# Similarity and convolution reordered with the token norm inside them; attention with eight buffers of shifted scores

## The diff under test

Attention: eight buffers of shifted scores in place of four; TensorE issues the scores of four units ahead before, and not after, it waits for exponentials and transposes; VectorE copies its transpose two units later, and two of its per-image steps move one unit later. Similarity: rewritten without a loop register. TensorE reads the channels where they lie, from the lower 64 partitions for one image and from a copy that GpSimd makes in the upper 64 for the other; ScalarE builds the diagonals and squares the products; VectorE multiplies once instead of twice; products run two groups ahead; the norm of each group and the weight preparation run inside, and the norm stage is gone. Convolution: three PSUM banks for the outputs in place of two, a norm bank each for the last two groups, another order on VectorE, the weight preparation in step 1 (ScalarE) and 2 (VectorE) in place of 7 and 8, and only the borders of the images cleared.

```diff
@@ -446,6 +446,7 @@
     def __init__(self, eps, banks):
         super().__init__(eps, True, banks[0])
         self.banks = banks
+        self.prior = [max((h for h in range(g) if banks[h] == banks[g]), default=None) for g in range(GROUPS)]
...
     def turned(self, g):
-        return ps[0:C, self.banks[g % len(self.banks)], :]
+        return ps[0:C, self.banks[g], :]
     def turn(self, pe, g):
-        if g >= len(self.banks):
-            pe.wait_ge(g_copied, g + (self.n0 + 1 - len(self.banks)))
+        if self.prior[g] is not None:
+            pe.wait_ge(g_copied, self.n0 + self.prior[g] + 1)
...
-    prob = sq[:, :, :].rearrange("p t c -> p (t c)").rearrange("p (b a n) -> p b a n", b=4, a=2)
+    prob = [v.rearrange("p t c -> p (t c)").rearrange("p (b a n) -> p b a n", b=4, a=2)[:, b, :, :]
+            for v in (sq[:, :, :], xn_tok[:, :, :]) for b in range(4)]
+    RING = len(prob)
...
-    O_HEADS, O_NORM, O_ADD = 12, 15, 19
+    O_HEADS, O_NORM, O_ADD = 13, 16, 19
...
             def step(i, k):
                 if k % 2:
                     return
+                if (unit := units(k, i, 0)) is not None:
+                    pe.wait_ge(shifted, unit[0] + 2)
+                scores(k, i)
                 if units(k, i, -LAG) is not None:
                     for copied in (pt_dve, pt_act):
                         pe.wait_ge(copied, i * (STEP // 2) + ((k - LAG) // 2 + 1))
...
-                                                           prob[:, (k + u) % SB, a, m * P:(m + 1) * P], idn[:, :])
+                                                           prob[(k + u) % RING][:, a, m * P:(m + 1) * P], idn[:, :])
                         last.then_inc(pt_ps, 1)
-                scores(k, i)
                 if (unit := units(k, i, -LAG)) is not None:
...
                 if (unit := units(k, i, 0)) is not None:
                     nt, hp = unit[1] // 4, unit[1] % 4
-                    if units(k, i, -SB) is not None:
-                        dve.wait_ge(pt_ps, unit[0] + (1 - SB))
+                    if units(k, i, -RING) is not None:
+                        dve.wait_ge(pt_ps, unit[0] + (1 - RING))
...
-                            out=prob[:, k % SB, a, :], in0=ps[:, k % SB, a * N:(a + 1) * N],
+                            out=prob[k % RING][:, a, :], in0=ps[:, k % SB, a * N:(a + 1) * N],
...
-                if (unit := units(k, i, -3)) is not None and k % 2:
+                if (unit := units(k, i, -5)) is not None and k % 2:
                     dve.wait_ge(pt_ps, unit[0] + 1)
-                    nc.vector.tensor_copy(prob_t[:, (k - 3) % 4, :], ps[:, 4, :]).then_inc(pt_dve, 1)
+                    nc.vector.tensor_copy(prob_t[:, (k - 5) % 4, :], ps[:, 4, :]).then_inc(pt_dve, 1)
...
 def similarity():
...
+    x_two = sbl("x2_two", [P, 2, GTOK])
...
+    tx = sbl("tx", [P, 2, TPG, C])
     dots = sbl("dots", [P, TPG, N])
-    inv = sbl("inv_norms", [P, 2, TPG, N])
+    dots_sq = sbl("dots_sq", [P, 2, TPG, N])
+    inv = sbl("inv_norms", [P, TPG, N])
...
+    norm = GroupNormInPlace(1e-5, [5] * 5 + [0, 1, 2])
+    PREPARE = (1, 2)
+    firsts = [slice(0, TPG), slice(TPG, NT)]
...
+            prepare_experts(F2, sp=sp)
+        @block.gpsimd
+        def _(pool):
+            def double(g):
+                nc.gpsimd.tensor_copy(x_two[C:P, g % 2, :],
+                                      xn_ch[0:C, g * GTOK:(g + 1) * GTOK]).then_inc(x_doubled, 1)
+            double(0)
+            double(1)
+            for s in range(STEPS):
+                if s + 2 < GROUPS:
+                    pool.wait_ge(dot_ps, s + 1)
+                    if s >= 3:
+                        norm.powered(pool, s - 3)
+                    double(s + 2)
+                if 0 <= s - 2 < GROUPS:
+                    pool.wait_ge(x_doubled, min(s + 3, GROUPS))
+                    norm.power(pool, s - 2)
...
+            def diagonal(g):
+                if g >= 2:
+                    act.wait_ge(inv_ps, g - 1)
+                act.wait_ge(inverted, 2 if g == 0 else 3)
+                for t in range(TPG):
+                    n = g * TPG + t
+                    last = nc.scalar.activation(diag[:, g % 2, t, :], idn[:, :], ACT.Copy,
+                                                scale=inv_sq[:, n:n + 1])
+                last.then_inc(diag_ready, 1)
+            def square_dots(g):
+                act.wait_ge(dot_ps, g + 1)
+                if g >= 1:
+                    act.wait_ge(relu_square, 2 * g)
+                nc.scalar.activation(dots[:, :, :], ps[:, g % 2 * 2:g % 2 * 2 + 2, :].rearrange(
+                    "p b (t n) -> p (b t) n", n=N), ACT.Relu).then_inc(relu_square, 1)
+                if g >= 2:
+                    act.wait_ge(o_ps, g - 1)
+                act.wait_ge(relu_square, 2 * g + 1)
+                nc.scalar.activation(dots_sq[:, g % 2, :, :], dots[:, :, :], ACT.Square).then_inc(relu_square, 1)
+            def mapped(g):
+                act.wait_ge(tx_ps, g + 1)
+                nc.scalar.copy(tx[:, g % 2, :, :], ps[:, 6, 0:TPG * C].rearrange("p (t c) -> p t c", t=TPG)
+                               ).then_inc(tx_copied, 1)
+            for tiles in firsts:
+                nc.scalar.activation(sq[:, tiles, :], xn_tok[:, tiles, :], ACT.Square).then_inc(squared, 1)
+            diagonal(0)
+            square_dots(0)
+            mapped(0)
+            diagonal(1)
+            for s in range(STEPS + 1):
+                if 0 <= s - 1 < GROUPS:
+                    act.wait_ge(o_ps, s)
                     nc.scalar.copy(o_ch[:, :], ps[:, 7, 0:N]).then_inc(o_copied, 1)
...
+                if s + 1 < GROUPS:
+                    square_dots(s + 1)
+                if s + 2 < GROUPS:
+                    diagonal(s + 2)
+                if s + 1 < GROUPS:
+                    mapped(s + 1)
+                if 0 <= s - 3 < GROUPS:
+                    norm.copy(act, s - 3)
+                if 0 <= s - 1 < GROUPS:
+                    norm.square(act, s - 1)
+                if s in PREPARE:
+                    for n in range(CHUNKS):
+                        if n * 2 // CHUNKS == PREPARE.index(s):
+                            split_weights(chunks_of(F2), (None, act, None), only=n)
+                if s == PREPARE[-1]:
+                    cast_small(act, None, False)
...
+            def products(g):
+                cols = slice(g * GTOK, (g + 1) * GTOK)
+                x_one = xn_ch[0:C, cols]
+                pe.wait_ge(x_doubled, g + 1)
+                if g >= 2:
+                    pe.wait_ge(relu_square, 2 * (g - 2) + 1)
+                for j in range(2):
+                    nc.tensor.matmul(ps[:, g % 2 * 2, j * N:(j + 1) * N], x_one[:, j * P:(j + 1) * P],
+                                     x_one[:, 0:N], start=True, stop=True)
+                    last = nc.tensor.matmul(ps[:, g % 2 * 2 + 1, j * N:(j + 1) * N],
+                                            x_two[C:P, g % 2, N + j * P:N + (j + 1) * P],
+                                            x_two[C:P, g % 2, N:2 * N], start=True, stop=True)
+                last.then_inc(dot_ps, 1)
...
+            def inverse(g):
+                pe.wait_ge(diag_ready, g + 1)
+                if g >= 1:
+                    pe.wait_ge(inv_taken, g)
+                nc.tensor.matmul(ps[:, 4, :], ones[:, :], diag[:, g % 2, :, :].rearrange("p t n -> p (t n)"),
+                                 start=True, stop=True).then_inc(inv_ps, 1)
...
+                    last = nc.tensor.matmul(ps[:, 6, t * C:(t + 1) * C],
+                                            xn_ch[:, g * GTOK + t * P:g * GTOK + (t + 1) * P],
+                                            map_w[:, :], start=True, stop=True)
+                last.then_inc(tx_ps, 1)
+            def turn(g):
+                pe.wait_ge(o_copied, g + 1)
+                if g >= 1:
+                    pe.wait_ge(added_o, g)
+                for j in range(2):
+                    last = nc.tensor.transpose(ps[:, 7, N + j * P:N + (j + 1) * P],
+                                               o_ch[:, j * P:(j + 1) * P], idn[:, :])
+                last.then_inc(ot_ps, 1)
+            def out(g):
+                pe.wait_ge(tx_copied, g + 1)
+                pe.wait_ge(sim, g + 1)
+                pe.sem_inc(pe_passed, 1)
+                for j in range(2):
+                    for b in range(2):
+                        last = nc.tensor.matmul(ps[b * C:(b + 1) * C, 7, 0:N], tx[:, g % 2, 2 * b + j, :],
+                                                dots_sq[:, g % 2, 2 * b + j, :], start=(j == 0), stop=(j == 1),
+                                                skip_group_check=True)
+                last.then_inc(o_ps, 1)
+            products(0)
+            products(1)
+            inverse(0)
             pe.wait_ge(loaded["l2"], want["l2"])
...
+            mapped(0)
+            for s in range(STEPS):
+                if 0 <= s - 1 < GROUPS:
+                    turn(s - 1)
+                if s + 1 < GROUPS:
```

(159 more changed lines are left out.)

33 lines of the change are left out of this document (5 added, 28 removed).

## The computation

```python
# layer 1, cut: 8 heads of 8 channels, 256 x 256 scores per image and head
attn = einsum('bhnd,bhmd->bhnm', qn, kn) * scale[None]
attn = softmax(attn + 16.0 * sigmoid(bias)[None], axis=-1)
out = einsum('bhnm,bhmd->bhnd', attn, v)     # then a projection

# layer 2
dots = einsum('bcp,bcq->bpq', xf, xf)
norms = sqrt(sum(xf * xf, axis=1))
denom = maximum(norms[:, :, None] * norms[:, None, :], 1e-8)
sim = square(relu(dots / denom))
tx = einsum('oc,bcq->boq', W, xf) + bias[None, :, None]
out = einsum('bpq,boq->bop', sim, tx)

# layer 3: a 3 x 3 convolution with weights of -1, 0 or 1
# around them
x = x + layer2_mixer(_ln_c(x))
t = to_tokens(x)
t = t + experts(_ln_t(t))
```

## Where the time went without the edit

| what | value |
|---|---|
| time, median of 3 (lowest to highest) | 1188.44 us (1188.05 to 1190.45) |
| the profiled execution: time, span | 1191.33 us, 1189.4 us |
| busy share of the span: PE, DVE, ACT, POOL | 77%, 64%, 52%, 21% |
| attention's units: first to last shift of scores | 510.8 to 689.5 us |
| similarity, and the norm stage behind it | 820.5 to 886.8 us, and 887.2 to 906.0 us |
| convolution, with its norm | 1068 to 1114.4 us |

### Its profile

One profiled execution on the slowest core, in us unless ns is written; L12 is line 12 of the kernel. 1 busy time (PEld: TensorE's weight loads), 2 busy tenths in 40 slices (PEclk: granted clock), 3 DMA queues, 4 the chain that ended last, 5 costly groups with the idle time before them and its releaser, 6 DMA issues. The chain is left out here.

```text
span 1189.4 us, 21796 instructions
## 1 busy us (share of the span) xinstructions
PE 915.5 (77%) x6760; PEld 602.4 (51%) x6760; DVE 763.0 (64%) x1954; ACT 624.4 (52%) x1257; POOL 249.3 (21%) x258
## 2 busy tenths in 40 slices
PE   4787625699999914678888858996955999967297
PEld 1575521499999914556666633343532333325242
DVE  6588769544444446878888867776577344445754
ACT  4435220244444434588777836874335777756254
POOL 2000110577777713000000010111001000006100
PEclk9556555799999967589999977996787999988689
DMA  3211160011101120001010100000000000000000
GB/s 116 65 54 56 30 89 27 17 27 25 24 26 24 25 85 1 36 28 54 35 53 35 45 18 1 1 0 20 0 19 18 1 0 0 0 8 13 1 0 36
DMA packets 25264, 33.04 MB, mean 28 GB/s; under 512 B 11376, under 2 KB 14422, under 8 KB 24814
## 3 DMA queue, kind: packets, MB, share of 16 engines
q1 hardware_dynamic: 20206, 27.50, 8.0%
q0 software_dynamic: 4992, 4.67, 1.9%
HBM read 19.31 MB, written 4.91 MB: 20 GB/s over the span
## 5 line engine op out<-in xcount | busy, mean ns | idle before, releaser
L1043 ACT ACTIVATE hid_stage<-ps,b_col_sb 128x512 f32<-128x512 f32 x192 | 123.0, 684 | 46.7 <-PE ps L984 46.6
L1672 DVE SCALAR_TENSOR_TENSOR routed_hid_stage<-ps,routed_act_stage 128x512 f32<-128x512 f32 (+1 forms) x117 | 70.5, 603 | 112.3 <-ACT routed_act_stage L1456 112.3
L2159 ACT ACTIVATE sq_sb<-sq_sb,nmax_stage 128x256 f32<-128x256 f32 x256 | 110.9, 499 | 34.0 <-DVE nmax_stage L2183 33.8
L1456 ACT ACTIVATE routed_act_stage<-ps 128x512 f32<-128x512 f32 x117 | 70.0, 598 | 96.0 <-PE ps L1745 96.0
L1755 PE MATMUL ps<-w_sb,routed_hid_stage 128*128 x936 | 117.5, 269 | 0.0
L1745 PE MATMUL ps<-routed_x_stage,w_sb 128*128 128x256 f16 x858 | 114.4, 275 | 0.7 <-ACT routed_x_stage L1464 0.6
L1755 PEld LDWEIGHTS ps<-w_sb,routed_hid_stage 128*128 128x128 f32 x936 | 113.6, 192 | 1.4
L984 PE MATMUL ps<-x_sb,w_sb 128*128 (+1 forms) x384 | 104.6, 391 | 5.7 <-ACT hid_stage L1043 5.7
L1001 PE MATMUL ps<-hid_stage,w_sb 128*64 128x512 f32 x384 | 104.9, 625 | 0.0
L2183 DVE CUSTOM_DVE_ANT_0 sq_sb<-ps,rel_bias_sb 128x256 f32<-128x256 f32 x256 | 94.2, 420 | 11.9 <-PE ps L2083 8.0
L1076 DVE TENSOR_TENSOR gated_stage<-ps,rt_sb 128x512 f32<-128x512 f32 x64 | 44.2, 691 | 86.6 <-PE ps L1016 86.2
(11 more groups left out here) (376 smaller groups left out, 1747.3 us busy)
## 6 DMA issues: line engine op xcount, KB each, us to landing
w_stage_sb<-f_w SPq DMA_DIRECT2D x32, 176.0 KB, 3.1
x_sb<-w_sb SPq DMA_DIRECT2D x16, 256.0 KB, 2.3
rt_sb<-vals_stage SPq DMA_DIRECT2D x16, 256.0 KB, 2.3
rel_bias_sb<-bias_bands SPq DMA_DIRECT2D x16, 128.0 KB
w_stage_sb<-f_w SPq DMA_DIRECT2D x14, 128.0 KB, 2.9
w_sb<-f_w SPq DMA_DIRECT2D x1, 1536.0 KB
routed_got_stage<-expert_rows,take_stage POOLq DMA_INDIRECT x78, 2.5
expert_out<-routed_rows_stage,give_stage POOLq DMA_INDIRECT x78, 2.2
```

The source lines that it names most:

```text
L1043: nc.scalar.activation(hid[:, n % RING, :], ps[:, n % H_BANKS, :], func, bias=b1_col[:, b:b + 1], scale=UNSCALE).then_inc(h_act, 1)
L1456: nc.scalar.activation(act_h[:, n, :], ps[:, H1 + (q + n) % 2, :], ACT.Silu, scale=UNSCALE).then_inc(h_act, 1)
L1672: last = nc.vector.scalar_tensor_tensor(hid[:, q % 2, n, 0:full], ps[:, H3 + (q + n) % 2, 0:full], UNSCALE, act_h[:, n, 0:full], ALU.mult, ...
L2159: last = nc.scalar.activation(prob[:, k % SB, a, :], prob[:, k % SB, a, :], ACT.Exp, bias=nmax[:, k % SB, a:a + 1], scale=-1.0)
```

## On the chip

Change in run time: -1.4%.

The changed kernel takes 1171.38 us (median of four, 1168.48 to 1175.19) against 1188.24 us of the kernel before, four runs each: a ratio of 0.9857 with a 95% interval of 0.9831 to 0.9884, or 14 to 20 us less. The forecast was 1157 us, in a range from 1142 to 1171 us, so the time lies 0.4 us beyond the range and 14 us above the forecast. The profiled execution took 1168.48 us, its span is 1166.7 us; the one of before took 1191.33 us, so the two traces lie 22.7 us apart, where the medians lie 16.9 us apart: the profiled execution of before is 3 us slower than its median, the one of the changed kernel 3 us faster.

What follows compares the result with a forecast made beforehand. The prediction took similarity to be bound by a chain VectorE and TensorE share and a slow clock, with no engine full in attention. Savings of 20 + 8 + 3 = 31 us gave 1157 us, range 1142 to 1171 us.

Steps and rivals of the forecast that it cites:

- the prediction's sum: Similarity with its norm: 8 steps of 6.4 us = 51 us, 5 us start-up, 10 us tail, 66 us in all.
- The single terms: Similarity: 5 us start-up, 8 steps of 6.4 us, 10 us from last output to last copy; removes 20 us.
- the prediction's start-up and first step: Similarity: 5 us for squares, diagonal and first product, then one step of 6.4 us.
- The convolution was forecast 3 us faster: Convolution: third output bank loosens one wait, clearing loses about 1 us, weight preparation leaves the tail; 3 us less.
- Attention was forecast 8 us faster: Attention: two units of lag and scores issued first raise TensorE's share from 0.87 to about 0.91; 8 us less.
- The wait that the prediction named: Attention: VectorE waiting 10.0 of 80 us for transposes before its copy; two units of lag take it away.
- The prediction's rival: Attention's late copy lengthens 64 pairs by 0.35 us (22 us); with similarity's slow clock (17 us), 1207 us; chance of slower 0.04.
- The prediction's 31 us: Whole kernel: 20 us from similarity, 8 us from attention and 3 us from the convolution, giving 1157 us.
- The last term: Convolution: 3 us less, from the third output bank, smaller clearing and earlier weight preparation.

## Looking back

### Why the prediction missed

**The main cause of the gain was right, in kind and in size.** The kernel is faster because similarity and its norm take less: 85.9 us before, 66.9 us after, where the prediction had 85.9 and 66. Of the 19 us, 10 lie behind the start of the last output product (22.5 us before, 12.4 after), because the norm is no longer a stage of its own; 6 lie in the seven steps between the first output product and the last (46.8 and 40.7 us), and 3 ahead of the first (16.6 and 13.8 us). Of the 6 us, 3.9 are the first of these steps, which took 9.4 us before, at 1.2 GHz throughout, and 5.5 us after, 3.8 us of it at 2.4 GHz; the prediction's sum has one length for all steps. With similarity's rewrite alone the kernel took 1172.91 us, a ratio of 0.9850, as much as the whole change.

The single terms were off both ways and nearly cancel: the first output product starts 13.8 us into the stage (the prediction's start-up and first step make 11.4), the other seven steps take 40.7 us (44.8), and from the last output product to the next stage it is 12.4 us (10). The steps are cheaper than forecast in the main because both engines need less than the prediction gave them: TensorE 4.9 us of a step of 5.6 at full clock, not 6.0 to 6.5, and VectorE 5.3 us, not about 6. VectorE waits for no other engine in such a step, so the step is now its own. TensorE gets below it in part because its products of one image and of the other run at the same time on the two halves of its rows: one pair starts at 858.06 and 858.07 us, and the eight instructions of a group take 1.1 us (858.06 to 859.19) where they took 2.0 before. First the kernel before, then the changed one:

```profile
868.53 1.99 PE L2289 MATMUL ps<-x_one_stage,x_zero_stage 65*128 65x256 f32 x8 [0.24 <-ACT x_zero_stage L2263]
...
858.06 0.48 PE L2332 MATMUL ps<-xn_ch_sb 64*128 64x256 f32 x1
...
858.07 0.48 PE L2334 MATMUL ps<-x_two_stage 64*128 64x256 f32 x1
```

The Trainium skill says this in "TensorE: Matmul & The Clock Gate", Part 3 on packing small matmuls: products whose operands lie in different row groups run concurrently. The trace agrees. What each edit inside similarity is worth was not measured apart.

**The convolution was forecast 3 us faster and is the step that failed.** The prediction counted its third output bank, the smaller clearing and the weight preparation, and did not read the new order of VectorE's step. That order makes the variance last, and the first instruction of the next step needs GpSimd's power of it: 1.2 us of idle VectorE in seven of eight groups, where before it was 0.03 us or less in seven of eight, and 4.16 us for a step in place of 3.5. Making the variance early again, and nothing else, takes 5.7 us from the stage (47.6 to 41.9 us) and gives 1163.28 us for the kernel, inside the forecast range. All the other edits of the convolution together are worth 2.3 to 4 us, the 41.9 us against 44.2 to 45.9 us in four traces with the old convolution: the term was right for what it looked at. With the late variance the stage is 1.7 to 3.4 us longer than the old one. The loss was to be seen in the diff beside the page of before, where the power takes 1.0 us:

```profile
L401 POOL TENSOR_TENSOR st_sb<-st_sb,neg_half_sb 128x4 f32 (+1 forms) x24 | 24.2, 1008 | 232.1 <-DVE st_sb L396 232.1
```

**Attention was forecast 8 us faster; it gains somewhat less, and in another way.** Its part alone gives a ratio of 0.9943, 6.8 us with an interval of 4 to 9.5, which does not rule out 8; by the traces the stage falls from 190.4 and 192.4 us (two traces with the old order) to 186.1 and 186.25 us (two with the new one), 4.2 to 6.3 us. The wait that the prediction named did vanish, 10.0 us of 80 before VectorE's copy. But the prediction took that wait for one that TensorE pays for. It was VectorE's slack; TensorE's own waits were the 7.5 us ahead of the projection, and after the change it waits 7.2 us for VectorE's copy; idle in all it is 9.3 of the 80 us before and 9.8 after. TensorE's busy share of the stage stays at 0.87, where the prediction had 0.91.

What differs is the clock. In both traces with the old order (the kernel before, and that kernel with similarity's part alone) the granted clock falls to 1.2 GHz for 3.4 us at a time, four and five times in the steady part, and each time TensorE had stood still for 1.2 to 1.5 us, ending at most 2.5 us before. Busy time by stretch, kernel before, two of the drops (from and to, length, then busy time and instructions of TensorE, its weight load, VectorE, ScalarE, GpSimd, and the granted clock as a share of 2.4 GHz; 0.51 is the lower level, 1.2 GHz, with an edge of the upper):

```profile
570.00:580.60 10.60, 8.74 (x118) 6.31 (x117) 8.88 (x40) 8.19 (x20) 0.00 (x0) 1.00 0.13 49
580.70:584.00 3.30, 3.30 (x30) 2.15 (x29) 2.09 (x7) 1.62 (x5) 0.00 (x0) 0.51 0.00 0
584.20:604.40 20.20, 17.53 (x227) 12.69 (x226) 16.87 (x74) 16.42 (x40) 0.00 (x0) 1.00 0.14 52
604.60:607.90 3.30, 3.30 (x30) 2.17 (x29) 2.81 (x10) 1.60 (x4) 0.00 (x0) 0.51 0.00 2
```

and TensorE's projection in its timeline, with the idle time before it:

```profile
579.67 0.66 PE L2145 MATMUL ps<-proj_w_stage,w_sb 65*128 65x64 f32 x4 [1.46 <-ACT w_sb L2167]
...
603.15 0.66 PE L2145 MATMUL ps<-proj_w_stage,w_sb 65*128 65x64 f32 x4 [1.43 <-ACT w_sb L2167]
```

The same part of the changed kernel has the full clock throughout (2.4 GHz):

```profile
580.00:600.00 20.00, 17.99 (x228) 12.79 (x228) 16.56 (x72) 16.41 (x39) 0.00 (x0) 1.00 0.14 52
600.00:620.00 20.00, 17.31 (x224) 12.54 (x222) 17.05 (x72) 16.33 (x39) 0.00 (x0) 1.00 0.14 52
```

In the kernel before two images take 23.5 us with a drop among them and 22.4 to 22.6 us without one; in the new order they take 22.4 us. So 0.9 of the 1.1 us that two images gain goes with the drops, and at most 0.2 us with the order itself. That the long stalls cause the drops is argued, not shown: two stalls of the kernel before, 1.2 us at 533.4 and 1.5 us at 555.6 us, have no drop behind them, the new order with the copy back at three units has stalls of up to 1.3 us and no drop, and moving the projection in the kernel before only moved the stalls, to a kernel of 1199.88 us with seven drops.

**The edits of attention hang together.** With the late copy but the scores back behind the transposes the kernel took 1287.52 us in its one run; with the early scores but the copy back at three units, 1181.11 us. Each half alone is a loss; the pair is a small gain. The prediction's rival, a copy that comes too late for TensorE, has a true core (7.2 of 80 us), but removing that wait costs more than it.

**The sum.** By the ratios of parts, similarity gives 17.9 us and attention 6.8 us, together 24.5, and the whole change 17; the difference of 7.5 us has an uncertainty of about 5.6 us, from the three intervals, and the 5.7 us that the late variance costs in the traces lie in it. With the variance early the kernel's ratio is 0.9789, and the product of the two parts, 0.9794, lies within its interval. The prediction's 31 us were 20 + 8 + 3, and the gain fell 14 us short. By the traces 5 to 6 us of that are the convolution, which lost 1.7 to 3.4 us in place of gaining 3, 2 to 4 us are attention and 1 us is similarity. The rest, 3 to 7 us, was traced to no stage: the two profiled executions lie 22.9 us apart and the medians 16.9 us. The last term is the only one with the wrong sign.

### What to carry to other kernels

When instructions of an in-order engine change places, look for each result that goes to another engine and comes back: it should leave as early in the step as it can, and come back to the last instruction that can wait for it. A wait on an engine that isn't the bound is no reserve of time; ask which wait the bounding engine itself has, and what will end last once it is gone. A stage whose work is small and whose instructions only hand over to each other, like the norm stage of 19 us here, is better run inside its neighbour's steps. Here the time behind the last output product fell from 22.5 to 12.4 us, and the steps, with the norm in them, were still shorter than before (5.4 us against 6.1 at full clock), because the other edits took more out of them than the norm put in.

### What the runs showed of the hardware

GpSimd's power on 128x4 takes 1.0 us in seven of the convolution's eight groups and 1.83 to 1.85 us in the first six of similarity of the changed kernel, where it starts under a VectorE instruction with two SBUF inputs:

```profile
864.03 1.22 DVE L2421 SCALAR_TENSOR_TENSOR dots_sq_stage<-inv_norms_stage,dots_sq_stage 128x1024 f32<-128x1024 f32 x1
...
864.27 1.85 POOL L401 TENSOR_TENSOR st_sb<-st_sb,neg_half_sb 128x4 f32<-128x4 f32 x1 [3.56 <-DVE st_sb L396]
```

It ends 0.9 us after VectorE's instruction, about its own length. The Trainium skill, "SBUF — State Buffer", on SBUF's two separate sides, says that a VectorE instruction with two SBUF inputs and a GpSimd instruction that reads SBUF shut each other out for the whole instruction. The trace agrees. VectorE's scaling, which needs the power, stands behind 1.3 us of other work there, so the wait cost no time in this step.

The clock of TensorE fell in a loop in which TensorE was busy 0.87 of the time and never stood for more than 1.5 us, and in another order of the same work, equally busy, with no stall over 0.7 us, it did not fall once in the steady part. Nor did it fall with the copy at three units, an order slower by 10 us with stalls of up to 1.3 us, in which TensorE was busy 0.81 of the time. The share of busy time alone doesn't tell whether the clock holds, and what does was not settled here.
